# Attention scores: even and odd heads of a query tile issued as one interleaved group

## The edit

The four calls `scores(e, t, hp)` of an item become two, `scores_near(e)` and `scores_far(e)`. Each issues both masks first and then, for each `k`, the products of the even and the odd head one after the other. The near pair is called where the near group of the even heads was; the far pair where the far group of the odd heads was. On VectorE the maxima of the far even heads move behind the copies of the near probabilities and `rotate(b + 1, 1, 1)`. ScalarE's list is not changed.

```diff
@@ VectorE's slot
                 if has(b + 1):
                     rotate(b + 1, 1, 0)
                 if has(b):
-                    maxima(b, 1, 0)
                     keep_probs(b, 0, 0)
                     keep_probs(b, 0, 1)
                 if has(b + 1):
                     rotate(b + 1, 1, 1)
                 if has(b):
+                    maxima(b, 1, 0)
                     maxima(b, 1, 1)
@@ TensorE
-            def scores(e, t, hp):
-                q = 4 * e + part(t, hp)
...
-                after(pe, p_done, q - 1)
-                pe.wait_ge(qT_done, 2 * e + 1 + t)
-                pe.wait_ge(kT_done, 2 * e + 1 + t)
+            def mask_scores(t, hp):
                 pe.matmul(sc[hp][:, :], identb[:, :],
                           mask[:, t, :].unsqueeze(1).broadcast_to([128, 4, 128]),
                           start=True, stop=False, skip_group_check=True)
+            def scores_near(e):
+                qe, ke = qT[e % 2], kT[e % 2]
+                after(pe, p_done, 4 * e)
+                pe.wait_ge(qT_done, 2 * e + 1)
+                pe.wait_ge(kT_done, 2 * e + 1)
+                for hp in range(2):
+                    mask_scores(0, hp)
                 for k in range(4):
                     cols = slice(k * 128, (k + 1) * 128)
-                    if t == 0:
+                    for hp in range(2):
+                        rows = slice(64 * hp, 64 * hp + 64)
                         last = pe.matmul(sc[hp][:, cols], qe[rows, k, 0:128], ke[rows, k, 0:128],
                                          start=False, stop=True, skip_group_check=True)
-                    else:
+                        if k == 3:
+                            last.then_inc(s_done, 1)
+            def scores_far(e):
+                qe, ke = qT[e % 2], kT[e % 2]
+                pe.wait_ge(p_done, 4 * e + 2)
+                pe.wait_ge(qT_done, 2 * e + 2)
+                pe.wait_ge(kT_done, 2 * e + 2)
+                for hp in range(2):
+                    mask_scores(1, hp)
+                for k in range(4):
+                    cols = slice(k * 128, (k + 1) * 128)
+                    for hp in range(2):
+                        rows = slice(64 * hp, 64 * hp + 64)
                         for w in range(2):
                             last = pe.matmul(sc[hp][64 * w:64 * w + 64, cols],
                                              qe[rows, k, 128 + 64 * w:192 + 64 * w],
                                              ke[rows, k, 64 + 64 * w:192 + 64 * w],
                                              start=False, stop=True, skip_group_check=True)
-                last.then_inc(s_done, 1)
+                        if k == 3:
+                            last.then_inc(s_done, 1)
@@ TensorE's slot
                 if has(b + 1):
                     query_key(b + 1, 1, 1)
-                if has(b):
-                    scores(b, 1, 0)
...
                 if has(b + 1):
                     value_rows(b + 1, 0)
                 if has(b):
-                    scores(b, 1, 1)
+                    scores_far(b)
                 if has(b + 1):
                     turn_query(b + 1, 0)
                     turn_key(b + 1, 0)
...
                 if has(b):
                     turn_probs(b, 1, 1)
                 if has(b + 1):
-                    scores(b + 1, 0, 0)
+                    scores_near(b + 1)
...
-                if has(b + 1):
-                    scores(b + 1, 0, 1)
                 if has(b):
                     turn_heads(b, 1)
```

More of the change, by code:

```diff
@@ L1542, in turn_key @@
                 turn(tb[0], rot_a[t][:, 1, :]).then_inc(tk_done, 1)
-            def scores(e, t, hp):
-                q = 4 * e + part(t, hp)
-                rows = slice(64 * hp, 64 * hp + 64)
-                qe, ke = qT[e % 2], kT[e % 2]
-                after(pe, p_done, q - 1)
-                pe.wait_ge(qT_done, 2 * e + 1 + t)
-                pe.wait_ge(kT_done, 2 * e + 1 + t)
+            def mask_scores(t, hp):
                 pe.matmul(sc[hp][:, :], identb[:, :],
@@ L1733, in _ @@
             tail_out(LAST)
-            scores(0, 0, 0)
+            scores_near(0)
             query_key(1, 0, 0)
@@ L1740, in _ @@
             tail_var(LAST)
-            scores(0, 0, 1)
             query_key(1, 1, 0)
```

## The computation

```python
q, k, v = jnp.split(h @ wqkv, 3, axis=-1)           # to 8 heads of 64
q = l2norm(q) * qs; k = l2norm(k) * ksc
q, k = rotary_xpos(q, k)
...
bq = q.reshape(b, h, w, WINDOW, d) * QK_SCALE       # WINDOW = 64
bk, bv = (look_around(bk), look_around(bv))         # the window before and its own
sim = jnp.einsum('bhwid,bhwjd->bhwij', bq, bk)
sim = jnp.where((i < j) | (i > j + WINDOW) | (j == -1), -jnp.finfo(sim.dtype).max, sim)
attn = jax.nn.softmax(sim, axis=-1)
out = jnp.einsum('bhwij,bhwjd->bhwid', attn, bv)
```

## The kernel as it stood

| | before |
|---|---|
| time, median of 3 runs | 408.32 us (406.89 to 409.52) |
| the profiled execution: its time, its span (slowest core) | 407.39 us, 405.6 us |
| cores' spans, granted clock | 401.2 to 405.6 us, 0.905 to 0.921 |
| TensorE busy | 333.1 us (82%) |
| VectorE busy | 322.7 us (80%) |
| ScalarE busy | 259.7 us (64%) |
| GpSimd busy | 187.9 us (46%) |
| chain that ended last, by engine | TensorE 48%, VectorE 28%, issue 8%, DMA queue 7%, ScalarE 5%, GpSimd 2% |
| score products in that chain | far 4% (L1563), near 4% (L1559), masks 2% (L1553) |

### Its profile

One profiled execution on the slowest core, in us unless ns is written; L12 is line 12 of the kernel. 1 busy time (PEld: TensorE's weight loads), 2 busy tenths in 40 slices (PEclk: granted clock), 3 DMA queues, 4 the chain that ended last, 5 costly groups with the idle time before them and its releaser, 6 DMA issues.

```text
span 405.6 us, 5950 instructions; the slowest of 8 cores (401.2 to 405.6 us)
## 1 busy us (share of the span) xinstructions
PE 333.1 (82%) x1889; PEld 225.2 (56%) x1889; DVE 322.7 (80%) x517; ACT 259.7 (64%) x520; POOL 187.9 (46%) x222
## 2 busy tenths in 40 slices
PE   3851975769658793868979989999999999999966
PEld 2621322225213331434558778887888888787845
DVE  3488999998999999996586978879797896874722
ACT  2796564876644463424655777877879687787743
POOL 3022645456667666574283654727364281532000
PEclk9995596996997989886968999999999999999996
DMA  6770000000000000000000000000000000000000
GB/s 139 178 200 2 2 0 0 0 1 0 0 2 0 1 1 0 0 0 0 2 0 2 3 0 2 0 2 2 2 0 2 0 2 2 15 2 14 2 13 14
DMA packets 10189, 6.14 MB, mean 15 GB/s; under 512 B 4801, under 2 KB 9263, under 8 KB 10159
## 3 DMA queue, kind: packets, MB, share of 16 engines
q1 hardware_dynamic: 10015, 5.70, 5.9%
q0 software_dynamic: 144, 0.07, 0.2%
HBM read 5.31 MB, written 0.52 MB: 14 GB/s over the span
## 4 chain that ended last, share of the span: by engine, by line
PE 48%; DVE 28%; issue 8%; SPq 7%; ACT 5%; POOL 2%; DMA 0%; POOLq 0%; DVEq 0%; ACTq 0%
DVE hst L998 13%; PE bank L1486 13%; PE dbu L1525 8%; DVE dbu L992 6%; SPq L402 5%; PE bank L1563 4%; PE bank L1559 4%; PE bank L1438 3%; ACT dA L594 3%; PE bank L1624 3%; PE bank L1601 3%; PE bank L1671 2%; PE bank L1605 2%; DVE cv L963 2%; PE bank L1553 2%
## 5 line engine op out<-in xcount | busy, mean ns | idle before, releaser
L465 POOL TENSOR_TENSOR hst<-hst,cs 128x1024 f32<-128x1024 f32 x32 | 77.1, 2410 | 59.4 <-DVE hst L998 54.6
L998 DVE TENSOR_TENSOR_SCAN hst<-dA,dbu 128x1024 f32<-128x1024 f32 x32 | 73.1, 2286 | 1.4 <-ACT dA L594 0.3
L1438 PE MATMUL bank<-hst,ident 128*128 128x512 f32 x128 | 69.7, 676 | 3.0 <-DVE z L1018 3.0
L1486 PE MATMUL bank<-wqkv,hT 128*128 128x512 f32 x144 | 51.1, 468 | 6.1 <-DVE rot_b L1105 6.1
L798 ACT ACTIVATE pr<-bank,nb,rn 128x128 f32<-128x128 f32 x128 | 48.6, 479 | 3.9 <-DVE nb L1132 3.8
L1413 PE MATMUL bank<-parts,sel 96*128 96x512 bf16 x32 | 14.0, 436 | 41.8 <-DVE dbu L992 41.6
L594 ACT ACTIVATE dA<-delta,a_neg 128x510 f32<-128x510 f32 x64 | 42.4, 710 | 7.2 <-DVE hst L998 5.7
L1438 PEld LDWEIGHTS bank<-hst,ident 128*128 128x128 f32 x128 | 28.0, 221 | 32.6 <-issue 26.3
L599 ACT ACTIVATE cs<-bank 128x512 f32<-128x512 f32 x32 | 19.0, 594 | 42.0 <-PE bank L1416 29.7
L992 DVE TENSOR_TENSOR dbu<-du,bank 128x1024 f32<-128x1024 f32 x32 | 39.3, 1227 | 4.7 <-PE bank L1413 2.5
L509 POOL TENSOR_TENSOR rot_a<-rot_a,rot_b 128x512 f32<-128x512 f32 x32 | 40.5, 1278 | 4.9 <-DVE rot_b L1105 4.2
(11 more groups left out here) (176 smaller groups left out, 722.9 us busy)
## 6 DMA issues: line engine op xcount, KB each, us to landing
wqkv_whole<-in_wqkv SPq DMA_DIRECT2D x2, 768.0 KB, 7.1
w_whole<-in_w SPq DMA_DIRECT2D x2, 341.0 KB
wo<-in_wo SPq DMA_DIRECT2D x1, 512.0 KB
out<-so SPq DMA_DIRECT2D x4, 128.0 KB, 1.8
wmod<-in_wmod SPq DMA_DIRECT2D x1, 384.0 KB, 6.2
xin<-in_x SPq DMA_DIRECT2D x2, 128.0 KB, 4.0
w_in<-in_W_in SPq DMA_DIRECT2D x1, 256.0 KB, 6.6
xin<-in_x SPq DMA_DIRECT2D x1, 256.0 KB, 7.7
```

What stands on the lines that cost most here:

```text
L465: pool.tensor_tensor(tile, tile, cs[n % 2][:, :].unsqueeze(1).broadcast_to([128, HALVES, TOK]), ALU.mult).then_inc(hc_done, 1)
L998: dve.tensor_tensor_scan(hst[n % RING][:, :, :].rearrange("p k s -> p (k s)"), dA[n % 2][:, :, :, :].rearrange("p k b s -> p (k b s)"), db ...
L1438: last = pe.matmul(yp[k][:, :], ident[:, :], hst[n % RING][:, k, :], start=(n == 0), stop=(n == STATE - 1))
L1486: last = pe.matmul(out, left[i], right[j], start=start and n == 0, stop=stop and n + 1 == len(pairs))
```

## Measured

Run time went up by 9.3%.

The changed kernel takes 446.22 us (444.79 to 446.89, 4 runs) against 408.05 us for the kernel before in the same comparison: a ratio of 1.0929, 95% interval 1.0883 to 1.0975. It is slower by some 38 us.

A forecast was written before the change was run, and what follows sets the result against it. TensorE was taken to bound the attention slots: a 2.9 us stall less 1 to 2 us saved gives about +1.4 us a slot, +10 us over some seven slots, so 418 us, range 403 to 426; slower by over 1% 0.64.

The forecast's parts named there:

- TensorE bounds the attention slots: In the attention slots TensorE is busy 24.10 of 24.10 us at full clock, so its work and any added wait count.
- The key copy ends about 5.4 us after the far group: Late far even-head exponentials precede the key copy in ScalarE's list; TensorE, which turned 2.55 us after, stalls some 2.9 us.
- The interleaving saves 1 to 2 us a slot: Score products on TensorE: near groups fall from 2.16 to about 1.1 us, far ones save 0 to 1 of 2.04.
- The sum: Per attention slot: 2.9 us stall less 1 to 2 us saved, about +1.4 us; over some seven slots +10 us.
- The way to the other side: VectorE and ScalarE, given earlier near scores, swallow the stall; 1 to 2 us a slot kept, about 398 us; faster 0.22.

## Looking back

### Why the prediction was wrong

The main cause of the slowdown is the order of ScalarE's list against the new place of the scores. The change issues the far scores of the even heads some 4 us later in the slot, but their exponentials still stand in ScalarE's list ahead of the reciprocal root and the key copy that TensorE needs at once. With only that one ScalarE call moved behind the copies the changed kernel took 413.6 us instead of 446.2, and with only the move of those scores and their maxima in the kernel before, nothing interleaved, it took 448.8 us instead of 408. The delay costs twice: as idle time of TensorE, and as work done at a lowered clock behind it.

The direction and this mechanism were forecast; the size was not (418 us, range 403 to 426). Point by point:

- *TensorE bounds the attention slots, and any wait put into its list counts.* Right: before, a slot was 24.11 us of TensorE work without a gap.
- *The key copy ends about 5.4 us after the far group, so TensorE stalls some 2.9 us a slot.* Nearly right. The copy ended 5.9 us after the far pair and the turn of the probabilities came 6.0 us after it, with 3.15 us of idle time in between. The forecast named the wait for the key copy alone; half of the stall already falls at the value product before it, which waits 1.57 us for the reciprocal root held up in the same place.
- *The interleaving saves 1 to 2 us a slot.* Right. At the full clock the far pair took 1.03 us instead of 2.04, the near pair 1.09 us instead of 2.16, and TensorE's work of a slot fell from 24.11 to 22.37 us.
- *The sum: +2.9 us less 1 to 2 us, about +1.4 us a slot, +10 us over some seven slots.* This is the step that failed. The seven slots gained 4.6 to 6.8 us each, 40 us together; the one taken apart went from 24.11 to 30.24 us, +6.13. Its stall of 3.15 us less the 1.74 us saved is the +1.4 us that was forecast; the other 4.7 us are two terms left out of the sum: all of TensorE's work was priced at the full clock, and the places that the moved work left were taken to close up for nothing.

The terms of that slot, as the traces give them: the pairs save 1.74 us; idle time adds 4.70 us (the stall of 3.15, a wait of 1.28 for the residual and one of 0.27 for `rot_a`, GpSimd's rotated keys); the lower clock adds 3.17 us, which is TensorE's busy time of 25.54 us in the changed kernel against 22.37 us for the same instructions with ScalarE's list put right. These make 6.13 us.

The larger term left out is the clock. After the two waits TensorE ran 6.9 us at a granted clock of 0.56, and its value product took 1.81 us where 1.00 was the time with the clock whole. That the idle time brings this on was tested: with these waits filled by repeated products the clock stayed at 1.00, the slot fell from 30.24 to 27.32 us, and the kernel from 446.2 to 436.3 us though it did more work. It does not bring it on each time: with the scores moved and nothing interleaved, one core kept its clock through a slot of 27.32 us, and another, with the same waits, fell to a mean of 0.80 and took 33.49 us. What decides between the two was not found. The Trainium skill ("TensorE: Matmul & The Clock Gate", section "HAM oscillation — how this bites in real kernels") tells of a matmul kernel whose waits for DMA let the clock gate fall to half rate again in every iteration. The trace of the changed kernel agrees, with waits for ScalarE in that place: six slots in a row on its slowest core have a mean clock of 0.89 or 0.94.

The other term left out is what the moved work had been doing where it stood. The far group of the even heads had kept TensorE busy while VectorE finished the residual; without it TensorE waits there, 1.28 us in the slot taken apart (7.9 us in all, 0.5 us before). The move of that group gives only some 0.5 us of this, as the wait is that long with the move alone. The rest comes with the near pair, as the near group of the odd heads no longer stands ahead of the output projection: VectorE's addition of the residual began 3.39 us after the start of that projection, and 3.39 us too with only the near groups paired in the kernel before, where it was 2.45 us without any change and 2.61 us with the move alone. Taking a saved microsecond out of such a place can give an idle microsecond. The same is seen with the near pair alone: 0.9 us less work in a full slot, 0.6 us less time, and 407.1 us for the kernel, a ratio of 0.9988 and no measurable difference, as a first slot and an end at a lower clock took back the rest.

*The way to the other side, that VectorE and ScalarE run ahead and swallow the stall,* did not come: ScalarE stood idle 3.86 us ahead of the late exponentials, which stand next in its list, and did none of the calls behind them in that time.

Not settled is the remainder with ScalarE's list put right, 413.6 us, a ratio of 1.0158 to the kernel before or some 6 us: its full slots are 0.4 us longer than before (24.52 against 24.11), and its first slot 3.0 us longer (28.57 against 25.59, at a clock of 0.94). In that first slot TensorE waits 0.60 us for the exponentials and, after one turn, 1.70 us for VectorE's `a_hf`, and then runs 5.3 us at a granted clock of 0.68; what the slot would take with these waits filled was not tried.

### What to carry to other kernels

When a producer is moved later in one engine's list, go through the lists of all engines that consume it and ask what stands behind the consumer: an in-order engine holds up everything behind it, and here the victims were a root and a copy that had nothing to do with the moved scores. Count a stall of TensorE twice, once for the idle time and once for the work that may run at the lower clock afterwards; in the slot taken apart the second was as large as the 3.15 us stall itself, and with the same waits on different cores it ranged from nothing to 6.2 us a slot. And before taking work out of a place, look at what other engine's delay it covers there.
